# Six local attention layers with the layer loop, and the attention loops inside it, written out on four of five engines

## The chip, the cores and the metric

The kernel runs on one NeuronCore of a Trainium2 chip. The metric is the device time of one execution in microseconds. Five engines work on their own instruction queues and meet at semaphores: TensorE (PE in the profile, with its weight loads as PEld), VectorE (DVE), ScalarE (ACT), GpSimd (POOL) and SyncE (SP), which only issues transfers here.

## The reference, cut to what matters

The input x is 2 sequences of 1024 tokens by 256 channels, in float32. Four stages are added to it in turn: cross-attention to a context of 77 tokens, a feed-forward block with ternary weights, a second (causal) cross-attention, and a stack of six local layers. The change touches the last stage only:

```python
for i in range(DEPTH):                      # DEPTH = 6, HEADS = 16, DIM_HEAD = 64
    x = attn_layer(shift_tokens(x), Wqkv[i], q_scale[i], k_scale[i], Wo[i]) + x
    x = ffn_layer(shift_tokens(x), ln_g[i], ln_b[i], W1[i], b1[i], W2[i], b2[i]) + x
```

shift_tokens takes the second half of the channels from the token before. attn_layer projects q, k and v (16 heads of 64), normalises and rotates q and k, lets each window of 64 tokens attend to itself and to the window before it, and projects back. ffn_layer is layer norm, a projection to two parts of 682, a gated GELU and a projection back.

## The kernel before, in words

The six layers are in local_layers. The residual x stays in on-chip memory in a tile called stream, as 8 tiles of 128 tokens for each of the 2 sequences. Each engine has its own program, written out by hand, and every engine's run_layer(layer, final) has the same two parts:

- *Attention* over 16 items, an item being one tile of one sequence. The helper attention() writes start, two items, a middle part of twelve items (tiles_of, four items at a time, three times) and the last two items. With straight=True the middle part is written three times; without, it is a loop of three turns. Before the change only TensorE has straight=True. GpSimd doesn't use attention(): it does tile 0 (both sequences) and then a loop of seven turns over tiles 1 to 7, rotate_tile (L1296).
- *Feed-forward* over 8 tiles (both sequences together). The helper feed_forward() writes tile 0, a loop of six turns over tiles 1 to 6 (L1079) and tile 7, on all engines.

Around run_layer each engine, SyncE among them, has `Fori(0, depth - 1)`, a loop of five turns for layers 0 to 4 with final=False, and behind it `Fori(depth - 1, depth)`, a loop of one turn for layer 5 with final=True. The branch of the first is at L2077 on TensorE, L1577 on VectorE, L1794 on ScalarE, L1338 on GpSimd and L1211 on SyncE.

In a loop the loop variable is a register of the engine. Counts for semaphores (item.this, layer_tiles, loads) are then worked out with register instructions at run time (snap), and a place in a tile is addressed through a register (bass.ds). With a Python integer the same lines give constants.

The order at a layer's end matters here. TensorE, in the step of tile 7, turns the first item's xs (L1806) for the next layer, then does the output products of the tile (L2065 to L2067). The next layer's start turns the second item's xs (L1806), waits for the weights, projects queries (L1813 to L1815), waits for VectorE's xT_split of the second item (the subtraction L1427, called split_xT) and so on. VectorE, at the end of the layer, adds the products to stream (L1560), splits Wo (L1440) and, in the next layer's start, does split_xT of the second item. SyncE loads the xs of each item from stream (L1118, L1120 and L1122, three transfers a piece) and reloads weights for the next layer; it waits for TensorE's transposes of the same xs buffer.

The first row maximum of an item, L1398 on VectorE (twice an item, one for each half of the heads), comes behind the item's scores. From there probs L1401 (subtraction), exponential L1651 on ScalarE, transposes L1829 on TensorE, copy L1656 on ScalarE and the value products L1886 on TensorE follow.

Of the kernel before, what the change touches and what calls it, by code (L numbers as in the profile page):

```python
# [32 lines left out]
TILES = TOKENS // P  # L33
# [849 lines left out]
def local_layers(nc, stream, ident, early, attn_w, ffn_w, rope_tables, depth, kept, out):  # L883
# [12 lines left out]
    with counters, ctx:  # L896
# [165 lines left out]
        def items(engine, layer_tiles, two, tiles):  # L1062

            first = engine.snap(layer_tiles + two * 2)
            count = [first] + [engine.snap(first + n) for n in range(1, tiles + 1)]
            return [AttentionItem(seq, two * 2 + b, count[b], count[b + 1], b % 2)
                    for b in range(tiles) for seq in range(SEQS)]
# [17 lines left out]
        def attention(engine, layer_tiles, start, step, straight=False):  # L1085


            these = items(engine, layer_tiles, 0, 2)
            start(these[0], these[1])
            step(None, these[0], these[1], these[2])  # L1090
            step(these[0], these[1], these[2], these[3])
            def tiles_of(two):
                these = items(engine, layer_tiles, two, 4)
                for i in range(2, 6):
                    step(these[i - 1], these[i], these[i + 1], these[i + 2])

            if straight:
                for two in range(TILES // 2 - 1):
                    tiles_of(two)
            else:  # L1100
                with engine.Fori(0, TILES // 2 - 1) as two:
                    tiles_of(two)
            these = items(engine, layer_tiles, TILES // 2 - 1, 2) + [None] * 2
            for i in range(2, 4):
                step(these[i - 1], these[i], these[i + 1], these[i + 2])
            return these[3]
# [111 lines left out]
        def _(pool):  # L1218
# [18 lines left out]
            def refine_norms(i, seq, norms_before):  # L1237

                cols = slice(i * HEADS, (i + 1) * HEADS)
                s, y, z = sums[seq][:, cols], inverse[seq][:, cols], newton[:]  # L1240
                pool.tensor_tensor(z, y, y, ALU.mult).then_inc(norm_step[i][seq], 1)  # L1241
                pool.wait_ge(norm_step[i][seq], norms_before + 1)
                pool.tensor_tensor(z, z, s, ALU.mult).then_inc(norm_step[i][seq], 1)
                pool.wait_ge(norm_step[i][seq], norms_before + 2)
                pool.tensor_tensor(z, three[:], z, ALU.subtract).then_inc(norm_step[i][seq], 1)
                pool.wait_ge(norm_step[i][seq], norms_before + 3)
                pool.tensor_tensor(y, y, z, ALU.mult).then_inc(norm_step[i][seq], 1)

            def add_rotated(i, seq, this):

                pool.wait_ge(cos_done[i][seq], this)
                pool.tensor_tensor(rot[i][:], rot[i][:], sin_part[i][:], ALU.add).then_inc(rotated[i][seq], 1)  # L1252

            def scale_by_norms(i, seq, this, norms):

                inv = inverse[seq][:, i * HEADS:(i + 1) * HEADS].rearrange("p (h o) -> p h o", o=1)
                pool.wait_ge(norm_step[i][seq], norms)
                pool.wait_ge(rotated[i][seq], this)
                pool.tensor_tensor(rot[i][:], rot[i][:], inv.to_broadcast([P, HEADS, HD]), ALU.mult)\  # L1259
                    .then_inc(normed[i][seq], 1)  # L1260
# [17 lines left out]
            def run_layer(layer, final):  # L1278
                layer_tiles = pool.snap(layer * TILES + 1)
                def rotate_tile(t, before, adds_first_keys=True):  # L1280
                    this = pool.snap(before + 1)
                    norms_before = pool.snap(before * NORM_OPS)
                    norms = pool.snap(this * NORM_OPS)
                    for seq in range(SEQS):
                        add_rotated(0, seq, this)
                        pool.wait_ge(seeded[0][seq], this)
                        refine_norms(0, seq, norms_before)
                        scale_by_norms(0, seq, this, norms)
                        pool.wait_ge(seeded[1][seq], this)
                        refine_norms(1, seq, norms_before)  # L1290
                        if seq or adds_first_keys:
                            add_rotated(1, seq, this)
                        scale_by_norms(1, seq, this, norms)

                rotate_tile(0, layer_tiles, adds_first_keys=False)
                with pool.Fori(1, TILES) as t:  # L1296
                    rotate_tile(t, pool.snap(layer_tiles + t))

                def inverse_stds(before, this):
                    for seq in range(SEQS):  # L1300
                        inverse_std(pool, moments[seq], epsilon[:], half_power[:], rstd[seq][:], moments_ready[seq],
                                    xn_ready[seq], rstd_step[seq], before, this)

                def start(before, this):
                    pieces = pool.snap(layer * 2 + 1)
                    inverse_stds(before, this)
                    second = pool.snap(this + 1)

                    pool.wait_ge(w1_hi_done, layer + 1)
                    for f in FORDER[::2]:  # L1310
                        lo, raw, hi = [part.rearrange("p (c s n) -> p c s n", c=KC, s=2)[:, :, :, f * FS:min(FF, f * FS + 2 * FS)]
                                       for part in (w1_lo_cols[:, :], fw[:, 0:W1_COLS], w1_hi_cols[:, :].bitcast(F32))]
                        pool.tensor_tensor(lo, raw, hi, ALU.subtract).then_inc(w1_lo_done, 1)

                    inverse_stds(this, second)
                    lead = 4 * DIM
                    pool.wait_ge(w2_hi_done, layer + 1)
                    pool.tensor_tensor(w2_lo_cols[:, 0:lead], w2_cols[:, 0:lead], w2_hi_cols[:, 0:lead].bitcast(F32),
                                       ALU.subtract).then_inc(w2_lo_done, 1)

                    pool.wait_ge(w2_lo_done, pieces)
                    pool.tensor_tensor(w2_lo_cols[:, lead:], w2_cols[:, lead:], w2_hi_cols[:, lead:].bitcast(F32),
                                       ALU.subtract).then_inc(w2_lo_done, 1)

                def step(t, before, this, following):
                    if following is not None:
                        if not isinstance(t, int):
                            inverse_stds(this, following)
                    elif not final:
                        pool.wait_ge(attn_w_loaded, (layer + 2) * DMA)  # L1330
                        pool.wait_ge(tables_loaded, (layer + 2) * DMA)
                        scale_tables()
                    if not final:
                        weights_lo(bass.ds(t * SPLIT, SPLIT), stage, this)

                feed_forward(pool, layer_tiles, start, step)

            with pool.Fori(0, depth - 1) as layer:  # L1338
                run_layer(layer, False)
            with pool.Fori(depth - 1, depth) as layer:  # L1340
                run_layer(layer, True)

        @block.vector
        def _(dve):
# [100 lines left out]
            def run_layer(layer, final):  # L1445
                layer_tiles = dve.snap(layer * TILES + 1)
# [70 lines left out]

                    dve.tensor_tensor(x_lo[:], source, x_hi[:].bitcast(F32), ALU.subtract).then_inc(xnT_split, 1)  # L1518

                last_item = attention(dve, layer_tiles, start, step)  # L1520

                def start(before, this):
                    pass
# [50 lines left out]

                feed_forward(dve, layer_tiles, start, step)

            with dve.Fori(0, depth - 1) as layer:  # L1577
                run_layer(layer, False)
            with dve.Fori(depth - 1, depth) as layer:
                run_layer(layer, True)  # L1580

        @block.scalar
        def _(act):
# [93 lines left out]
            def run_layer(layer, final):  # L1677
                act.preload_act_table_set("natural_log_exp_and_others")
                layer_tiles = act.snap(layer * TILES + 1)
# [79 lines left out]
                    act.wait_ge(hidden_ready[1], before * 2)  # L1759
                    act.activation(x_hi[:], out, ACT.Copy).then_inc(xnT_copied, 1)  # L1760

                attention(act, layer_tiles, start, step)
                act.preload_act_table(ACT.Gelu)

                def start(before, this):
# [25 lines left out]

                feed_forward(act, layer_tiles, start, step)

            with act.Fori(0, depth - 1) as layer:  # L1794
                run_layer(layer, False)
            with act.Fori(depth - 1, depth) as layer:
                run_layer(layer, True)

        @block.tensor
        def _(pe):  # L1800
# [273 lines left out]

                feed_forward(pe, layer_tiles, start, step)

            with pe.Fori(0, depth - 1) as layer:  # L2077
                run_layer(layer, False)
            with pe.Fori(depth - 1, depth) as layer:
                run_layer(layer, True)  # L2080


def begin(nc, stream, ident, early, cross, bit_raw, x, context, xattn, head_rows, causal, bit_w, rope, band, attn_w):
# [169 lines left out]
```

## Time and profile before

| | |
|---|---|
| median of 3 runs | 3259.44 us (3254.63 to 3261.66) |
| profiled execution | 3259.04 us |
| its span | 3256.8 us |
| mean granted share of TensorE's clock | 0.981 |
| TensorE busy | 3012.4 us, 92% |
| VectorE busy | 2241.6 us, 69% |
| ScalarE busy | 1729.2 us, 53% |
| GpSimd busy | 1315.2 us, 40% |
| first row maximum of layer 0 | at 478.6 us |

The span runs from the first to the last instruction; the profiled time has some 2 us around it. The local layers take it from about 440 us on. In rows of a timeline the two numbers are start and duration in us, and the brackets give idle time of the engine before the instruction and who ended it; "issue" means that the profile shows no wait for it. In rows of one source line the three numbers are shortest, median and longest duration in ns, then first and last start in us. A q behind an engine's name is its sequencer: register steps, branches and issues of transfers.

### The profile page before, as it was taken

The page shows a single profiled execution, that of the slowest core. Times are in us where ns is not written, and L with a number is a line of the kernel's source. Part 1 is how long each engine was busy: PE and PEld are TensorE (multiplying, and loading weights), DVE is VectorE, ACT ScalarE, POOL GpSimd, SP SyncE. Part 2 cuts the span into 40 slices and gives each one's busy share as a digit, 9 for nine tenths or more (in the row PEclk, how much of TensorE's full clock was granted, in tenths as well). Part 3 has the DMA queues.
Part 4 walks back from the last instruction along what each step waited for, and adds up shares of the span by engine and source line. Part 5 has one row for each costly group of instructions (what it writes and reads, how often), then busy time and mean ns, then how long its engine had stood idle before and what let it go on. Part 6 is the DMA issues. An engine that isn't in the chain of part 4 may idle for free.

```text
span 3256.8 us, 80492 instructions
## 1 busy us (share of the span) xinstructions
PE 3012.4 (92%) x31026; PEld 2621.6 (80%) x31034; DVE 2241.6 (69%) x3552; ACT 1729.2 (53%) x2726; POOL 1315.2 (40%) x1677
## 2 busy tenths in 40 slices
PE   6867959999989999989999999999899999999999
PEld 5645848887978888978888878889788889888889
DVE  5785757777567776577776677775677775677765
ACT  3654535555555555555555555555555555555554
POOL 1022334445244444244444344443344452444440
PEclk8998989999999999999999999999999999999999
DMA  3000010001210001110002200012100012100011
GB/s 132 5 36 2 16 47 21 21 20 36 58 55 21 21 19 54 47 48 21 21 20 61 67 21 21 21 31 58 59 21 21 21 34 63 51 19 21 21 34 49
DMA packets 85790, 115.09 MB, mean 35 GB/s; under 512 B 13036, under 2 KB 70906, under 8 KB 82170
## 3 DMA queue, kind: packets, MB, share of 16 engines
q1 hardware_dynamic: 72570, 67.98, 6.9%
q10 hardware_dynamic: 12928, 42.91, 5.2%
q8 instruction: 221, 3.62, 0.5%
q14 instruction: 71, 0.58, 0.1%
HBM read 55.93 MB, written 4.19 MB: 18 GB/s over the span
## 4 chain that ended last, share of the span: by engine, by line
PE 52%; DVE 17%; issue 7%; ACT 6%; POOL 2%; DMA 2%; SPq 1%; DVEq 0%; ACTq 0%; POOLq 0%
PE pair L1829 11%; DVE top L1398 6%; DVE sums L1387 4%; PE pair L1930 3%; DVE probs L1401 3%; PE pair L1932 3%; PE pair L1931 3%; PE pair L1886 3%; ACT probs L1651 3%; PE pair L1813 3%; PE pair L1815 3%; PE pair L1870 3%; PE pair L1814 3%; PE small L1835 3%; PE small L1837 3%
## 5 line engine op out<-in xcount | busy, mean ns | idle before, releaser
L1252 POOL TENSOR_TENSOR rot<-rot,sin_part 128x1024 f32<-128x1024 f32 x186 | 443.5, 2385 | 457.6 <-DVE rot L1372 457.4
L1651 ACT ACTIVATE probs<-probs 128x1024 f32<-128x1024 f32 x192 | 203.3, 1059 | 331.3 <-DVE probs L1401 331.3
L1259 POOL TENSOR_TENSOR rot<-rot,inverse 128x1024 f32<-128x1024 f32 x192 | 365.9, 1906 | 20.9
L1930 PE MATMUL pair<-x_hi,w_hi 128*114 128x256 f32 (+1 forms) x1152 | 329.9, 286 | 7.8 <-DVE x_lo L1518 7.6
L1932 PE MATMUL pair<-x_hi,w_lo 128*114 128x256 f32 (+1 forms) x1152 | 324.7, 282 | 0.0
L1931 PE MATMUL pair<-x_lo,w_hi 128*114 128x256 f32 (+1 forms) x1152 | 323.9, 281 | 0.0
L1813 PE MATMUL pair<-wqkv_hi,x_hi 128*128 128x512 f32 x768 | 320.6, 417 | 2.9 <-DVE rot L1372 2.9
L1815 PE MATMUL pair<-wqkv_hi,x_lo 128*128 128x512 f32 x768 | 302.8, 394 | 0.0
L1814 PE MATMUL pair<-wqkv_lo,x_hi 128*128 128x512 f32 x768 | 300.8, 392 | 0.0
L1602 ACT ACTIVATE work<-pair 128x1024 f32<-128x1024 f32 x186 | 189.2, 1017 | 161.9 <-PE pair L1815 161.9
L1398 DVE TENSOR_REDUCE top<-pair 128x8 f32<-128x1024 f32 x192 | 234.2, 1220 | 51.7 <-PE pair L1871 47.1
L1656 ACT ACTIVATE probsT<-pair 128x1024 f32<-128x1024 f32 x192 | 196.5, 1024 | 125.0 <-PE pair L1829 125.0
L1241 POOL TENSOR_TENSOR newton<-inverse 128x16 f32<-128x16 f32 x192 | 41.6, 217 | 530.0 <-ACT inverse L1613 530.0
L1886 PEld LDWEIGHTS pair<-V,probsT 128*64 128x64 f32 x3072 | 193.4, 137 | 74.6 <-issue 53.6
L1401 DVE TENSOR_TENSOR probs<-pair,top 128x1024 f32<-128x1024 f32 x192 | 235.1, 1225 | 8.6
L1886 PE MATMUL pair<-V,probsT 128*64 128x65 f32 x3072 | 217.6, 224 | 24.8 <-ACT probsT L1656 24.6
L1829 PE MATMUL pair<-ident,rot 128*128 128x128 f32 x1536 | 208.6, 280 | 32.2 <-DVE rot L1372 17.1
L1372 DVE TENSOR_TENSOR rot<-pair,layer_tables 128x1024 f32<-128x1024 f32 x192 | 233.9, 1218 | 0.0
L1776 ACT ACTIVATE work<-pair,fw 114x256 f32<-114x256 f32 (+1 forms) x288 | 133.0, 470 | 188.1 <-PE pair L1932 188.0
L1829 PE MATMUL pair<-ident,probs 128*128 128x128 f32 x1536 | 206.7, 278 | 27.1 <-ACT probs L1651 22.8
L1835 PE MATMUL small<-wo_hi,oT_hi 128*128 128x256 f32 x768 | 229.8, 299 | 0.0
L1361 DVE TENSOR_TENSOR sin_part<-pair,layer_tables 128x512 f32<-128x512 f32 x192 | 131.7, 686 | 141.5 <-ACT work L1602 141.5
(251 smaller groups left out, 9087.2 us busy)
## 6 DMA issues: line engine op xcount, KB each, us to landing
V<-V ACTq DMA_DIRECT2D x96, 260.0 KB, 2.9
probs<-in_attn_w SPq DMA_DIRECT2D x40, 384.0 KB, 3.2
fw<-in_ffn_w ACTq DMA_DIRECT2D x6, 2140.0 KB, 9.1
xs<-stream SPq DMA_DIRECT2D x192, 64.0 KB
xs<-stream SPq DMA_DIRECT2D x192, 63.5 KB
attn_rest<-in_attn_w SPq DMA_DIRECT2D x6, 1152.0 KB, 5.3
layer_tables<-in_rope SPq DMA_DIRECT2D x6, 1024.0 KB, 5.7
bit_raw<-in_bit_w SPq DMA_DIRECT2D x3, 1024.0 KB, 12.5
```

What stands on the lines that cost most here:

```text
L1252: pool.tensor_tensor(rot[i][:], rot[i][:], sin_part[i][:], ALU.add).then_inc(rotated[i][seq], 1)
L1259: pool.tensor_tensor(rot[i][:], rot[i][:], inv.to_broadcast([P, HEADS, HD]), ALU.mult)\
L1398: dve.tensor_reduce(top[:, cols], scores, AXIS_X, ALU.max).then_inc(top_ready[half][seq], 1)
L1401: dve.tensor_tensor(probs[:, half], scores, top[:, cols].rearrange("p (h o) -> p h o", o=1) .to_broadcast([P, HALF, P]), ALU.subtract).the ...
L1813: mm(out, hi[:, c, :], w_hi[:, c, :], start=(c == 0), stop=False)
L1814: mm(out, hi[:, c, :], w_lo[:, c, :], start=False, stop=False)
L1815: final = mm(out, lo[:, c, :], w_hi[:, c, :], start=False, stop=(c == KC - 1))
L1829: final = tr(pairs[g][:, c // 4, (c % 4) * P:(c % 4 + 1) * P], rows[:, c * P:(c + 1) * P], ident[:])
L1886: mm(out[0:WINDOW, :], probsT[half][:, at, 0:WINDOW], V[seq][1 - b][:, head, :], start=True, stop=True)
L1930: mm(out, w1_hi[:, c, at:at + n], x_hi[:, c, :, :], start=(c == 0), stop=False)
L1931: mm(out, w1_hi[:, c, at:at + n], x_lo[:, c, :, :], start=False, stop=False)
L1932: last = mm(out, w1_lo[:, c, at:at + n], x_hi[:, c, :, :], start=False, stop=(c == KC - 1))
```

## The change

On TensorE, VectorE, ScalarE and GpSimd the two layer loops become a Python loop, so that six layers are written one behind the other with the layer as a constant. VectorE's and ScalarE's attention gets straight=True, and GpSimd's loop over tiles 1 to 7 becomes a Python loop. feed_forward keeps its loop on every engine. SyncE keeps both layer loops and all its inner loops. No compute instruction, semaphore or transfer is added or removed.

```diff
@@ gpsimd, run_layer
                 rotate_tile(0, layer_tiles, adds_first_keys=False)
-                with pool.Fori(1, TILES) as t:
+                for t in range(1, TILES):
                     rotate_tile(t, pool.snap(layer_tiles + t))
@@ gpsimd, vector, scalar and tensor, each with its own engine
-            with pool.Fori(0, depth - 1) as layer:
-                run_layer(layer, False)
-            with pool.Fori(depth - 1, depth) as layer:
-                run_layer(layer, True)
+            for layer in range(depth):
+                run_layer(layer, layer == depth - 1)
@@ vector
-                last_item = attention(dve, layer_tiles, start, step)
+                last_item = attention(dve, layer_tiles, start, step, straight=True)
@@ scalar
-                attention(act, layer_tiles, start, step)
+                attention(act, layer_tiles, start, step, straight=True)
```

## Rows read from the trace of the kernel before

**Rows 1.** The page: busy time of each engine, and the chain by engine.
```profile
PE 3012.4 (92%) x31026; PEld 2621.6 (80%) x31034; DVE 2241.6 (69%) x3552; ACT 1729.2 (53%) x2726; POOL 1315.2 (40%) x1677
...
PE 52%; DVE 17%; issue 7%; ACT 6%; POOL 2%; DMA 2%; SPq 1%; DVEq 0%; ACTq 0%; POOLq 0%
```

**Rows 2.** Waits of TensorE over the span: us in total, times, longest us.
```profile
PE small L1806 <- issue: 7.2, 4, 2.0
```

**Rows 3.** Row maxima L1398, one layer each: min/median/max ns, first to last start.
```profile
L1398 DVE TENSOR_REDUCE top<-pair x32: 1210/1224/1226, 478.6 to 801.5; 128x8 f32<-128x1024 f32 x32
...
L1398 DVE TENSOR_REDUCE top<-pair x32: 1211/1224/1226, 945.5 to 1268.4; 128x8 f32<-128x1024 f32 x32
...
L1398 DVE TENSOR_REDUCE top<-pair x32: 1210/1224/1226, 1413.1 to 1735.9; 128x8 f32<-128x1024 f32 x32
...
L1398 DVE TENSOR_REDUCE top<-pair x32: 1212/1224/1226, 1881.1 to 2203.9; 128x8 f32<-128x1024 f32 x32
...
L1398 DVE TENSOR_REDUCE top<-pair x32: 1210/1224/1226, 2348.0 to 2670.9; 128x8 f32<-128x1024 f32 x32
...
L1398 DVE TENSOR_REDUCE top<-pair x32: 1212/1221/1226, 2812.8 to 3134.7; 128x8 f32<-128x1024 f32 x32
```

**Rows 4.** Output products L2065 of a layer's last tile, layers 0 to 4.
```profile
L2065 PE MATMUL small<-w_hi,hidden_hi x12: 279/279/357, 916.2 to 920.2; 114*128 114x256 f32 x10, 113*128 113x256 f32 x2
...
L2065 PE MATMUL small<-w_hi,hidden_hi x12: 279/279/355, 1383.1 to 1387.0; 114*128 114x256 f32 x10, 113*128 113x256 f32 x2
...
L2065 PE MATMUL small<-w_hi,hidden_hi x12: 276/276/355, 1850.5 to 1854.3; 114*128 114x256 f32 x10, 113*128 113x256 f32 x2
...
L2065 PE MATMUL small<-w_hi,hidden_hi x12: 276/276/356, 2318.7 to 2322.5; 114*128 114x256 f32 x10, 113*128 113x256 f32 x2
...
L2065 PE MATMUL small<-w_hi,hidden_hi x12: 279/279/363, 2785.2 to 2789.2; 114*128 114x256 f32 x10, 113*128 113x256 f32 x2
```

**Rows 5.** Layer loop branch: TensorE over the span, VectorE at edge 0/1.
```profile
L2077 PEldq COMPARE_BRANCH  x5: 78/3472/3864, 918.5 to 2787.9; - x5
...
L1577 DVEq COMPARE_BRANCH  x1: 56/56/56, 921.5 to 921.5; - x1
L1577 DVEq FUSED_REGOPS  x1: 63/63/63, 927.4 to 927.4; - x1
```

**Rows 6.** Branches of inner loops: feed-forward (L1079), VectorE's attention (L1101).
```profile
L1079 PEldq COMPARE_BRANCH  x36: 83/215/233, 846.2 to 3245.2; - x36
...
L1101 DVEq COMPARE_BRANCH  x2: 56/64/72, 1067.0 to 1152.1; - x2
...
L1101 DVEq FUSED_REGOPS  x2: 139/139/139, 1067.3 to 1152.4; - x2
```

**Rows 7.** Timeline at edge 0/1 (TensorE, VectorE), then at edge 4/5 (VectorE).
```profile
922.34 0.44 PE L1806 MATMUL small<-ident,xs 128*128 128x128 f32 x2 [1.65 <-issue]
...
927.59 0.42 DVE L1427 TENSOR_TENSOR x_lo<-small,x_hi 128x256 fp32r<-128x256 f32 x1 [3.65 <-issue]
...
2792.89 0.42 DVE L1427 TENSOR_TENSOR x_lo<-small,x_hi 128x256 fp32r<-128x256 f32 x1
```

**Rows 8.** Stops before transposes L1806 in attention (us, times): layer 1, layer 5.
```profile
  issue: 3.8, 13
...
  issue: 3.1, 13
```

**Rows 9.** Longest waits of TensorE in attention of layer 1.
```profile
PE pair L1886 <- ACT probsT L1656: 4.2, 15, 1.1
PE pair L1829 <- ACT probs L1651: 3.6, 9, 1.8
```

**Rows 10.** The page: the larger instruction queue: packets, MB, share of 16 engines.
```profile
q8 instruction: 221, 3.62, 0.5%
```

**Rows 11.** SyncE's issues (timeline) and one landing (chain), edge 0/1.
```profile
914.28 2.49 SPq L1122 DMA_DIRECT2D xs<-stream  x1
...
911.81 4.04 DMA xs<-stream
```

More of the change, by code:

```diff
@@ L1575, in run_layer @@
                 feed_forward(dve, layer_tiles, start, step)
[L1577 to L1580, printed above, removed]
+            for layer in range(depth):
+                run_layer(layer, layer == depth - 1)
         @block.scalar
@@ L1792, in run_layer @@
                 feed_forward(act, layer_tiles, start, step)
[L1794 to L1797, printed above, removed]
+            for layer in range(depth):
+                run_layer(layer, layer == depth - 1)
         @block.tensor
@@ L2075, in run_layer @@
                 feed_forward(pe, layer_tiles, start, step)
[L2077 to L2080, printed above, removed]
+            for layer in range(depth):
+                run_layer(layer, layer == depth - 1)
 def begin(nc, stream, ident, early, cross, bit_raw, x, context, xattn, head_rows, causal, bit_w, rope, band, attn_w):
```

## The prediction

> **What bounds the kernel now.** First the page: TensorE is busy for 92% of the span, VectorE for 69%, ScalarE for 53%, GpSimd for 40% [rows 1]. So an edit pays only where it lets TensorE start something sooner; an instruction less on VectorE, ScalarE or GpSimd is worth nothing by itself. The chain that ended last says the same: 52% of it is TensorE, and 7% is "issue", time for which no waited-for work is found [rows 1]. The change touches control flow alone, so issue time is what I look for.
>
> Then TensorE's waits over the whole span: among them are four stops before the input transposes at L1806 that end in "issue", 7.2 us in total, 2.0 at most [rows 2]. Four is the number of back edges of the layer loop: layers 0 to 4 run in it, layer 5 stands in a second loop of one turn.
>
> That second loop is the key. The profiled kernel already holds two forms of a layer on one chip: five turns with the layer in a register, entered (after the first) by a jump back, and one copy entered by falling through. Its TensorE code has one more thing in common with what the change makes: it does no register work in attention. Two series of rows measure the difference.
>
> **(a) From the first feed-forward output product (L2065) of a layer's last tile to the first row maximum (L1398) of the next layer** [rows 3, 4]: 945.5 - 916.2 = 29.3 us, 1413.1 - 1383.1 = 30.0, 1881.1 - 1850.5 = 30.6, 2348.0 - 2318.7 = 29.3 over the four back edges, and 2812.8 - 2785.2 = 27.6 where layer 5 is entered by falling through.
>
> **(b) From the first to the last row maximum of a layer's attention** [rows 3]: 322.9, 322.9, 322.8, 322.8 and 322.9 us in layers 0 to 4, 321.9 in layer 5.
>
> **What happens at a back edge.** On TensorE's queue the branch of the layer loop takes 3472 ns, against 78 ns where it is not taken [rows 5]. On VectorE the branch is short, but the next instruction of the loop (the register step of L1577) begins at 927.4 after a branch at 921.5, 5.9 us [rows 5]. These are not waits for a semaphore. The short loops don't do this: the branch of TensorE's feed-forward loop takes at most 233 ns, and VectorE's attention loop goes on 0.3 us after its branch [rows 6]. I read the long ones as fetching code that is no longer held. The Trainium skill says this (Runtime: NRT & Kernel Launch, Instruction fetch mechanics): a taken branch to a place outside the window of code that an engine holds must fetch it before it goes on, whereas code in sequence is fetched ahead. The trace agrees, with 3472 against 78 ns.
>
> What it costs the work: at the edge 0 to 1 TensorE stands 1.65 us before the second transpose pair, and VectorE 3.65 us before x_lo, which TensorE needs for the second item's projection [rows 7]. In the fall-through VectorE's row for the same x_lo, at 2792.89, has no idle time before it [rows 7].
>
> **The change, part by part.**
> 1. *Four back edges go* on TensorE, VectorE, ScalarE and GpSimd. By (a): 29.3 + 30.0 + 30.6 + 29.3 - 4 x 27.6 = 8.8 us. All four engines' stalls are in that one difference, which is why I do not add 3.5 and 5.9. I start (a) behind the xs transposes on purpose. Those wait for a load by SyncE, and SyncE keeps its loop.
> 2. *The layer number becomes a constant*, and with it the counts that TensorE computes in registers ahead of a wait, such as `loads` before the transposes at L1806. The 13 stops there sum to 3.8 us in layer 1 and to 3.1 in layer 5, where `layer` is the constant of a loop of one turn [rows 8]. By (b): 1.0 + 1.0 + 0.9 + 0.9 + 1.0 = 4.8 us over five layers; 0.7 a layer of it is seen at L1806, and I take the rest along because the pair of rows is of the same code.
> 3. *VectorE's and ScalarE's attention loops become straight*: 12 back edges each of 0.3 us [rows 6]. Nothing: layer 5 still has these loops and its items are as fast, because TensorE sets their pace: its two largest waits in a layer's attention are 4.2 and 3.6 us of 322.9 [rows 3, 9]. If that cover were gone, 12 x 0.3 = 3.6 us would be the whole.
> 4. *GpSimd's tile loop becomes straight*: 7 turns and so 6 back edges a layer, which I bound by VectorE's 0.3 us each [rows 6]. Nothing, as GpSimd is idle for 60% of the span [rows 1]; without that cover 36 x 0.3 = 10.8 us. TensorE's two largest waits don't name it [rows 9].
> 5. *More code to stream.* No row has VectorE running a whole attention straight. The nearest is TensorE, which already streams straight attention: its queue has most of the instruction packets, 221 of them, in 0.5% of the DMA engines' time [rows 10]. VectorE, ScalarE and GpSimd will fetch more than now, at a rate far below TensorE's (3552, 2726 and 1677 instructions against 31026 [rows 1]). Bounds: nothing, or one stall like VectorE's 5.9 us in each layer, 35 us; I take nothing, since TensorE at its much denser stream shows none and VectorE's first pass over layer 5's copy shows none at 2792.89 [rows 7].
> 6. *Feed-forward loops and SyncE are kept*; TensorE's branch there stays at 0.2 us [rows 6]. Nothing. The queues keep their order; no DMA or wait is moved or added.
> 7. *Entry of layer 0* and the end after layer 5: no back edge there before. Nothing.
>
> Sum: 8.8 + 4.8 = 13.6 us off. The profiled execution took 3259.0 us (span 3256.8 and 2.2 around it), so 3245.4; its time is 0.4 below the median of 3259.44, and I forecast **3245.5 us**.
>
> **Late next.** SyncE: it issues the last piece of the second sequence's xs at 914.28 [rows 11]. The same kind of transfer issued at 911.81 landed after 4.04 us [rows 11], so this one should be there by 918.4. TensorE, without its 1.65 us, would want it at 920.7 in place of 922.34 [rows 7]. That leaves 2.3 us of slack. The transposes of the first xs lie ahead of the start of (a), so whatever SyncE's own back edge costs them stays as it is.
>
> **Rivals.**
> *A. SyncE takes the stall over.* Its back edge stays, its loads come later than in the fall-through from which (a) takes 27.6, and TensorE waits for them. Against it: the 2.3 us of slack. Deciding point: a landing more than 2.3 us later than the rows make it. Then some or all of the 8.8 us is not got, and the time is 3246 to 3254.3 (3259.0 - 4.8).
> *B. Slower: a kept loop begins to refetch.* Every feed-forward loop now stands six times at other addresses. If one comes to lie so that its start is dropped while its end runs, each of its 5 turns back pays what the layer loop pays. For VectorE that is 5 x 5.9 = 29 us in one layer, giving 3275; for TensorE, with 1.65 of 3.47 us uncovered, 5 x 1.65 = 8 us a layer, which takes two layers to pass the gain (3262). It decides from one layer on VectorE, or two on TensorE. (The stalls of part 5's upper bound, 35 us, are counted in this rival's chance too.) The same page of the Trainium skill has engines hold only two blocks of code and fetch ahead in sequence, which is what such a case would need. Against it: the loops of this kernel, at all their places, do not show it: of TensorE's 36 feed-forward branches none is over 233 ns, and VectorE's attention loop, four items long, is held [rows 6].
> *C. More gained.* VectorE's and ScalarE's register steps turn out to be in the chain that ends TensorE's 4.2 us of waits for probsT and 3.6 us for probs in a layer [rows 9]. If a fifth of them goes in six layers, 9 us more, 3236. Against: these are waits behind full-size operations of both engines, and no row shows an idle engine in between; for: those register steps stand in all six layers, so (b) can't have seen them go.
> *D. No effect*, because the stalls are made up later: (a) and (b) would have to be lost again within a layer in which TensorE has hardly any idle time. It speaks against it that layer 5 keeps its lead.
>
> **Numbers.** Forecast as it stands (3241 to 3250): 0.68. A: 0.13. B: 0.07. C: 0.09. D: 0.03. Range 3237 to 3254: low by C in part, and by the largest edge (30.6 - 27.6 = 3.0 us) four times with (b), 16.8 us; high by A. About 0.87 of the chance is within. What a measurement can tell from no change is 0.2%, 6.5 us: faster means under 3252.9. Nearly all of the forecast, C and most of A are there: 0.86 faster, 0.08 same, 0.06 slower.
>
> **What would show it.** In the new profile: (a) near 27.6 us (28.1 if SyncE adds half a microsecond) and (b) near 321.9 at all layers; no "issue" stop before L1806 of 1.65 us or L1427 of 3.65 at a layer's start; feed-forward branches still at 0.2 us; more instruction packets. Wrong: a new "DMA xs<-stream" wait at L1806 (A), "issue" stops inside feed-forward tiles (B), layers under 321 us (C), or new "issue" stops in VectorE's or ScalarE's attention at one place of the code (part 5).

## The result, and the profile after

The changed kernel takes **3234.68 us** (median; 3229.90 to 3235.55), the kernel before 3258.27 us in the same comparison (3254.63 to 3263.05): 0.9924 of the time, interval 0.9914 to 0.9935, so 23.6 us less. Forecast were 13.6 us less and a range down to 3237.0. The direction holds; the size is outside the range.

The page of the changed kernel, which answers to [rows 1] and [rows 10] (busy time of each engine, instruction queues, the chain by engine):

```profile
PE 3009.7 (93%) x31026; PEld 2627.7 (81%) x31034; DVE 2233.8 (69%) x3552; ACT 1728.9 (53%) x2726; POOL 1314.2 (41%) x1677
q8 instruction: 211, 3.46, 0.4%
q14 instruction: 82, 0.67, 0.1%
PE 53%; DVE 16%; issue 6%; ACT 6%; POOL 2%; DMA 1%; SPq 1%; DVEq 0%; ACTq 0%; POOLq 0%
```

The engines do the same operations as before, the same number of times, and TensorE's busy time hardly moves (3009.7 for 3012.4 us). What went is time between operations. The two instruction queues hold 293 packets; before they held 292.

The row maxima of each layer (L1396 now) answer to [rows 3]: first and last start.

```profile
L1396 DVE TENSOR_REDUCE top<-pair x32: 1209/1220/1226, 478.4 to 799.2; 128x8 f32<-128x1024 f32 x32
...
L1396 DVE TENSOR_REDUCE top<-pair x32: 1211/1220/1226, 2790.0 to 3111.2; 128x8 f32<-128x1024 f32 x32
```

Attention takes 320.8, 320.8, 320.9, 320.9, 320.7 and 321.2 us in the six layers. The forecast was 321.9 in each, so all six are under it.

The windows of the changed kernel, each from a layer's first output product in the last tile (L2059, [rows 4]) to the next layer's first row maximum. The columns are the stretch, its length, each engine's busy time and operations (PE, PEld, DVE, ACT, POOL), TensorE's granted clock (1.00 is 2.4 GHz, 0.50 is 1.2 GHz), the share of the DMA engines and GB/s:

```profile
913.90:940.10 26.20, 22.28 (x156) 19.00 (x158) 18.15 (x21) 13.18 (x20) 13.28 (x13) 0.93 0.32 107
1375.70:1403.10 27.40, 22.25 (x152) 18.53 (x154) 18.16 (x22) 13.22 (x20) 13.27 (x13) 0.94 0.32 105
1839.00:1865.20 26.20, 22.28 (x156) 18.99 (x159) 18.15 (x21) 13.25 (x20) 13.27 (x13) 0.93 0.33 107
2300.70:2328.10 27.40, 22.24 (x152) 18.53 (x154) 18.15 (x22) 13.18 (x20) 13.27 (x13) 0.94 0.32 105
2763.70:2790.00 26.30, 22.38 (x153) 19.02 (x156) 18.15 (x21) 13.45 (x20) 13.27 (x13) 0.94 0.32 107
```

The same windows of the kernel before:

```profile
916.20:945.50 29.30, 21.41 (x156) 17.50 (x158) 18.26 (x22) 13.07 (x20) 13.27 (x13) 1.00 0.30 99
1383.10:1413.10 30.00, 22.72 (x155) 18.70 (x158) 18.36 (x22) 13.07 (x19) 13.29 (x13) 0.94 0.30 97
1850.50:1881.10 30.60, 23.80 (x153) 19.68 (x156) 18.19 (x21) 13.06 (x19) 13.28 (x13) 0.89 0.30 95
2318.70:2348.00 29.30, 21.20 (x152) 17.27 (x155) 18.23 (x21) 13.07 (x19) 13.29 (x13) 1.00 0.31 99
2785.20:2812.80 27.60, 23.67 (x157) 20.00 (x159) 18.32 (x23) 13.54 (x20) 13.27 (x13) 0.88 0.31 103
```

The edges are 26.2 to 27.4 us now, where I had forecast 27.6. The last row before is the one that I took as the price of an edge without a back edge, and it is the one with the lowest granted clock, 0.88. A fall-through edge at full clock takes 26.1 us (measured below).

So the 23.1 us between the two spans (3256.8 - 3233.7) lie here:

| stretch | before, us | after, us | difference |
|---|---|---|---|
| up to the first row maximum | 478.6 | 478.4 | -0.2 |
| attention, six layers | 1936.2 | 1925.3 | -10.9 |
| last row maximum to first output product, six layers | 113.0 | 114.9 | +1.9 |
| feed-forward tiles, six layers | 572.8 | 571.9 | -0.9 |
| five edges | 146.8 | 133.5 | -13.3 |
| after the last output product's start | 9.6 | 9.9 | +0.3 |

The waits over the span of the changed kernel (us in total, times, longest). In that list the four stops of the input transposes that ended in "issue" [rows 2] are gone, and VectorE's before x_lo (L1425, L1427 before) have nearly gone. And a wait has shrunk that I had not counted:

```profile
DVE x_lo L1425 <- issue: 0.3, 1, 0.3
...
PE pair L1823 <- ACT probs L1647: 11.4, 7, 1.8
```

The same two rows of the kernel before ([rows 9] showed layer 1's part of the second):

```profile
DVE x_lo L1427 <- issue: 15.6, 4, 4.3
...
PE pair L1829 <- ACT probs L1651: 22.8, 55, 1.8
```

TensorE waited for probs 55 times, and 7 times now. In layer 1 the small stops before the transposes sum to 2.9 us in 13, where [rows 8] had 3.8. TensorE's feed-forward branches are as short as in [rows 6]:

```profile
L1079 PEldq COMPARE_BRANCH  x36: 76/215/225, 844.0 to 3221.8; - x36
```

### The profile page after: what moved, and what is told of

Its sections match the earlier page's. It is cut to its first block, busy times and chain, and to the rows that moved or that the text cites. A ratio compares the mean times of both kernels' runs of the same rounds, so it can differ in the third digit from the quotient of the medians.

```text
span 3233.7 us, 78922 instructions
## 1 busy us (share of the span) xinstructions
PE 3009.7 (93%) x31026; PEld 2627.7 (81%) x31034; DVE 2233.8 (69%) x3552; ACT 1728.9 (53%) x2726; POOL 1314.2 (41%) x1677
## 4 chain that ended last, share of the span: by engine, by line
PE 53%; DVE 16%; issue 6%; ACT 6%; POOL 2%; DMA 1%; SPq 1%; DVEq 0%; ACTq 0%; POOLq 0%
PE pair L1823 11%; DVE top L1396 6%; PE pair L1924 4%; DVE sums L1385 3%; PE pair L1926 3%; PE pair L1925 3%; DVE probs L1399 3%; PE pair L1880 3%; PE pair L1807 3%; PE pair L1809 3%; PE pair L1808 3%; ACT probs L1647 3%; PE pair L1864 3%; PE small L1831 3%; PE small L1829 3%
## 5 line engine op out<-in xcount | busy, mean ns | idle before, releaser
L1647 ACT ACTIVATE probs<-probs 128x1024 f32<-128x1024 f32 x192 | 203.3, 1059 | 320.8 <-DVE probs L1399 320.5
L1396 DVE TENSOR_REDUCE top<-pair 128x8 f32<-128x1024 f32 x192 | 234.1, 1219 | 54.2 <-PE pair L1865 54.2
L1880 PE MATMUL pair<-V,probsT 128*64 128x65 f32 x3072 | 218.6, 224 | 24.2 <-ACT probsT L1652 24.2
L1772 ACT ACTIVATE work<-pair,fw 114x256 f32<-114x256 f32 (+1 forms) x288 | 133.0, 469 | 188.8 <-PE pair L1926 188.7
L1359 DVE TENSOR_TENSOR sin_part<-pair,layer_tables 128x512 f32<-128x512 f32 x192 | 131.7, 686 | 137.2 <-ACT work L1598 137.2
```

The costliest lines, as they stand in the source:

```text
L1396: dve.tensor_reduce(top[:, cols], scores, AXIS_X, ALU.max).then_inc(top_ready[half][seq], 1)
L1880: mm(out[0:WINDOW, :], probsT[half][:, at, 0:WINDOW], V[seq][1 - b][:, head, :], start=True, stop=True)
```

## The experiments

All times are medians; the kernel before took 3257.7 to 3258.6 us beside them. Attention, edges and layer ends were read in each kernel's profile as above (us, summed over layers or edges). Two profiles of nearly the same code differ by up to 2 us in the edges, as e6 (133.0) and e7 (131.3) show beside the changed kernel:

| kernel | time | attention | edges | layer ends |
|---|---|---|---|---|
| before | 3258.3 | 1936.2 | 146.8 | 113.0 |
| after | 3234.7 | 1925.3 | 133.5 | 114.9 |
| e1, inner loops alone | 3251.6 | 1932.6 | 144.8 | 113.0 |
| e2, layer loops alone | 3237.0 | 1930.8 | 131.7 | 113.6 |
| e3, before without one VectorE step | 3251.2 | 1931.3 | 145.5 | 112.7 |
| e4, TensorE's layer loop back | 3246.7 | 1929.0 | 143.5 | 113.6 |
| e5, VectorE's layer loop back | 3249.1 | 1928.9 | 145.2 | 114.2 |
| e10, TensorE and VectorE alone | 3239.4 | 1931.0 | 133.6 | 112.8 |

**e1, only the inner loops.** On the kernel before, the attention loops of VectorE and ScalarE and the tile loop of GpSimd are written out; all layer loops stay.

```diff
-                with pool.Fori(1, TILES) as t:
+                for t in range(1, TILES):
@@ vector
-                last_item = attention(dve, layer_tiles, start, step)
+                last_item = attention(dve, layer_tiles, start, step, straight=True)
@@ scalar
-                attention(act, layer_tiles, start, step)
+                attention(act, layer_tiles, start, step, straight=True)
```

> The kernel before with only the inner loops of VectorE, ScalarE and GpSimd written out; the layer stays in a register. Theory now (the gain in attention is register steps, not branches): VectorE still computes its counts in registers, x_lo of every other item stays 0.105 us late, the back edges of the layer loop stay: 3258 us, within 2 us of before. Rival (the turns of the inner loops cost time): 6 to 7 us faster than before, 3252 us.

Measured: 3251.59 us, ratio 0.9979 (0.9970 to 0.9988), so 6.1 us less. Row maxima of layer 5, and VectorE's register step for x_lo (L1425) in layer 1:

```profile
L1398 DVE TENSOR_REDUCE top<-pair x32: 1211/1220/1226, 2806.2 to 3127.0; 128x8 f32<-128x1024 f32 x32
...
L1425 DVEq ALU_OP  x7: 45/45/45, 946.5 to 1200.8; - x7
```

Layer 5 falls from 321.9 [rows 3] to 320.8 us; layers 0 to 4 fall by 0.5 each, to 322.4. The expectation had no gain here and missed. In layer 5 the layer number was a constant already; with the inner loop gone, the item number is one too, and x_lo has no register step left on VectorE there (its sequencer has 14 waits for L1426 in that layer and no step). In layers 0 to 4 the layer is still in a register, and the steps before x_lo stay.

Most of the 0.5 us in those layers is another register step of VectorE, for the count that the subtraction behind the row maximum (L1401) waits for. In layer 1 of the kernel before it stands in the third, seventh, eleventh and fifteenth item, the first of each turn of the loop and the first of the last two; in e1 the same line has 32 waits and no step:

```profile
L1400 DVEq ALU_OP  x4: 40/40/45, 988.6 to 1243.9; - x4
```

With the step the subtraction starts 1.35 us after the row maximum (kernel before), without it 1.26 us (changed kernel, same item):

```profile
987.33 1.23 DVE L1398 TENSOR_REDUCE top<-pair 128x8 f32<-128x1024 f32 x1 [0.29 <-PE pair L1871]
988.68 1.23 DVE L1401 TENSOR_TENSOR probs<-pair,top 128x1024 f32<-128x1024 f32 x1
```

```profile
981.70 1.23 DVE L1396 TENSOR_REDUCE top<-pair 128x8 f32<-128x1024 f32 x1 [0.26 <-PE pair L1865]
982.96 1.22 DVE L1399 TENSOR_TENSOR probs<-pair,top 128x1024 f32<-128x1024 f32 x1
```

Four such steps make 0.36 us a layer. A further 2.0 us of the difference is at the edges, no more than two such profiles can differ by, though VectorE's stops before x_lo there sum to 6.3 us in place of 15.6 (see e5).

**e2, only the layer loops.** The changed kernel with the three inner loops put back (e1's diff the other way round).

> The changed kernel with the inner loops of VectorE, ScalarE and GpSimd put back; only the layers are written out. Theory now: the attention of every layer is near 321.9 us, as layer 5 of the kernel before (VectorE's counts are in registers again, TensorE's are constants), the layer edges are as in the changed kernel: 3234.7 + 6.6 = 3241 us. Rival (layers written out are the whole effect): 3235 us.

Measured: 3237.00 us, ratio 0.9933 (0.9919 to 0.9947), so 2.3 us more than the changed kernel, from comparisons whose intervals overlap, and 4 us less than expected. The trace separates them better. Row maxima in layer 1:

```profile
L1396 DVE TENSOR_REDUCE top<-pair x32: 1211/1220/1226, 943.0 to 1264.9; 128x8 f32<-128x1024 f32 x32
```

Attention takes 321.9 us here, exactly what the prediction's (b) asked for, and 320.8 in the changed kernel. That is 5.5 us over six layers from the inner loops, which the shorter edges and layer ends of e2 partly hide in the total. The rows show where they are. From an item's first row maximum to its second, e2 takes 0.20 us longer in the third, seventh and eleventh item of a layer and 0.11 us in the fifth, ninth and thirteenth, and nothing in the others. That is 0.93 us a layer in layers 0 to 4, and over six layers it leaves 0.3 us of the difference for all else: the turns of the loops themselves, and the inner loops of ScalarE and GpSimd. In the six items VectorE has a register step before x_lo; in the three with 0.20 it has the step of e1 as well. So the 5.5 us are VectorE's register steps. The window of one edge of e2, with TensorE at full clock throughout:

```profile
2766.40:2792.50 26.10, 20.95 (x156) 17.55 (x159) 18.16 (x22) 13.55 (x20) 13.27 (x13) 1.00 0.33 108
```

Four of e2's five edges take 26.1 us. A back edge at full clock takes 29.3 (two rows of the windows before), so one costs 3.2 us there, not the 1.7 that the first of my four differences made it.

**e3, one register step less.** Before x_lo, VectorE waits for two semaphores, each against a count that it works out in a register. The second wait is implied by the first: ScalarE's copy, for which the first wait is, has itself waited for the same count of v_ready (L1586). On the kernel before:

```diff
                 dve.wait_ge(xT_copied[seq], item.this)
-                dve.wait_ge(v_ready[seq], item.before * 2)
                 dve.tensor_tensor(xT_lo[seq], x_bank.rearrange("p (c n) -> p c n", c=KC),
```

> The kernel before without VectorE's second wait ahead of x_lo (v_ready; the ScalarE copy that the first wait is for has waited for it already), so without the register steps that compute its count. All loops stay. Theory now: x_lo of every other item comes 0.1 us sooner and TensorE's wait for probs of the second half goes, 8 items x 0.11 us x 6 layers = 5 to 7 us faster than before: 3252 us. Rival (those steps are not on the path; the inner loops or the code fetch made the difference): 3258 us.

Measured: 3251.22 us, ratio 0.9982 (0.9973 to 0.9991), so 6.5 us less (interval 2.9 to 8.8 us) for one wait, and its step of 45 ns that stands before every second item's x_lo. Between the profiled executions attention falls by 4.9 us, 0.7 to 1.0 a layer, and the edges by 1.3. Row maxima in layer 1 and TensorE's wait for probs over the span:

```profile
L1398 DVE TENSOR_REDUCE top<-pair x32: 1211/1220/1226, 943.4 to 1265.4; 128x8 f32<-128x1024 f32 x32
...
PE pair L1828 <- ACT probs L1650: 13.4, 10, 1.8
```

The 55 stops for probs became 10. The mechanism can be seen in VectorE's timeline. In the kernel before, in every second item, x_lo starts 0.20 us after the small operation ahead of it (1033.80 - 1033.60):

```profile
1033.60 0.18 DVE L1390 TENSOR_TENSOR sums<-sums,smallest 128x16 f32<-128x16 f32 x1
1033.80 0.42 DVE L1427 TENSOR_TENSOR x_lo<-small,x_hi 128x256 fp32r<-128x256 f32 x1
```

In the changed kernel it starts after 0.09:

```profile
1006.47 0.18 DVE L1388 TENSOR_TENSOR sums<-sums,smallest 128x16 f32<-128x16 f32 x1
1006.56 0.42 DVE L1425 TENSOR_TENSOR x_lo<-small,x_hi 128x256 fp32r<-128x256 f32 x1
```

There are two steps of 45 ns, one for each wait (L1425 and L1426). They run on VectorE's own sequencer while the operation ahead of x_lo runs, but that one is only 0.18 us long and does not cover them both; e3 takes one away. The row maximum behind x_lo is then 0.1 us late, and with it the exponential and TensorE's turn of probs. No row of VectorE shows a wait there, which is why I found nothing. The sequencer's rows in layer 1, before and after:

```profile
L1426 DVEq ALU_OP  x7: 45/45/45, 949.2 to 1203.9; - x7
```

```profile
L1424 DVEq EVENT_SEMAPHORE  x14: 21/21/21, 943.8 to 1217.7; - x14
```

The waits stay; the steps are gone. e3 takes a wait and its step out together; that the step is what costs rests on this pair of rows and on layer 5 of e1, where the wait stays and the step goes.

**e4 to e7, one engine's layer loop back.** Each is the changed kernel with this on one engine (here TensorE), inner loops written out:

```diff
-            for layer in range(depth):
-                run_layer(layer, layer == depth - 1)
+            with pe.Fori(0, depth - 1) as layer:
+                run_layer(layer, False)
+            with pe.Fori(depth - 1, depth) as layer:
+                run_layer(layer, True)
```

*TensorE.* 

> The changed kernel with TensorE's layer loop put back; the other engines are as changed. Theory now: TensorE's register steps return (0.95 us x 5 layers = 4.8) and its branch of 3.5 us returns with 1.65 us uncovered at 4 edges (6.6): 3246 us. Rival (one engine's back edge costs the whole 3.1 us an edge): 3252 us.

Measured: 3246.70 us, ratio 0.9965 (0.9951 to 0.9978), 12.0 us more than the changed kernel. The branch of its loop (L2071) and its waits:

```profile
L2071 PEldq COMPARE_BRANCH  x5: 78/3387/3604, 914.1 to 2774.9; - x5
```

```profile
PE small L1800 <- issue: 6.8, 4, 1.8
```

Both are those of [rows 2, 5] again. Edges cost 10.0 us more, attention 3.8. Three of the four back edges took 28.2 to 28.4 us and one 31.1, with two low stretches of the clock in it. The 3.8 us lie from an item's second row maximum to the next item's first, where e2 and the changed kernel differ little: TensorE's register steps and VectorE's cost at different places.

*VectorE.* 

> The changed kernel with VectorE's layer loop put back, its attention stays straight; the other engines are as changed. Theory now: the register steps ahead of x_lo return in layers 0 to 4 (1.1 us x 5 = 5.5, of which the first kernel of these experiments showed that half may come back) and VectorE's 5.9 us back edge alone delays rot, for which TensorE waits 2.8 us at each layer start already, so most of an edge's 3.2 us: 3234.7 + 5.5 + 4 x 3 = 3252 us. Together with TensorE's loop alone (12.0 us) that is more than the whole change, because one edge's stalls overlap. Rival (the stall of the edge is TensorE's own; VectorE's is hidden): 3238 to 3240 us.

Measured: 3249.05 us, ratio 0.9969 (0.9958 to 0.9980), 14.4 us more. The edge 0 to 1, on its sequencer and in its timeline:

```profile
L1575 DVEq COMPARE_BRANCH  x1: 56/56/56, 918.0 to 918.0; - x1
L1575 DVEq FUSED_REGOPS  x1: 63/63/63, 924.5 to 924.5; - x1
```

```profile
918.45 2.29 DVE L1438 TENSOR_TENSOR wo_lo<-attn_rest,wo_hi 128x2048 fp32r<-128x2048 f32 x1
924.68 0.42 DVE L1425 TENSOR_TENSOR x_lo<-small,x_hi 128x256 fp32r<-128x256 f32 x1 [3.95 <-issue]
```

The next instruction comes 6.5 us after the branch; 2.3 us of it are covered by the wo_lo subtraction, 3.95 are not. In the changed kernel x_lo starts 2.2 us after wo_lo (919.15 and 921.35), with nothing between the two.

Edges cost 11.7 us more, attention 3.6. The two engines' edges, 10.0 and 11.7 us, add to more than the whole 13.3: TensorE's stall is mostly over before VectorE's ends. VectorE's alone makes the edge as late as both (29.4 us at full clock for 29.3), TensorE's alone some two thirds of that (28.2 to 28.4). That the stalls do not add is what (a) assumed. But the stall has no fixed size. From VectorE's branch to its next instruction it is 5.9 to 6.5 us in the kernel before, 3.0 to 4.7 us in e1 and 3.0 to 4.4 us in e3, though those keep all layer loops; four of their eight back edges took 28.1 to 28.6 us. So the 3.2 us an edge hold for the kernel before. Why one step less changes the stall is not shown.

*ScalarE.* 

> The changed kernel with ScalarE's layer loop put back. Theory now: ScalarE's back edge (2.6 us after the branch) falls under its own copies and table load, its register steps are in no chain: 3235 us, within 2 us. Rival (any engine's back edge costs): 3245 us.

Measured: 3234.07 us, ratio 0.9925 (0.9911 to 0.9938), no difference to the changed kernel. Its stall is there, 2.6 us between the branch (L1790, at 914.8) and the next instruction (917.4), but hidden.

*GpSimd.* 

> The changed kernel with GpSimd's layer loop put back (its tile loop stays written out, so a layer of it is longer than before). Theory now: GpSimd waits there for VectorE's first rot and loses nothing: 3235 us, within 2 us. Rival: the first rot addition is late and TensorE's wait for it grows: 3238 us or more.

Measured: 3234.72 us, ratio 0.9929 (0.9915 to 0.9943), no difference either. GpSimd's jump back over its whole layer hardly stalls: the next instruction comes 0.27 to 0.31 us after the branch here, and 0.26 to 0.27 us in the kernel before.

**e10, only the two engines that matter.** The layer loops of TensorE and VectorE written out on the kernel before, all else as it was.

```diff
-            with dve.Fori(0, depth - 1) as layer:
-                run_layer(layer, False)
-            with dve.Fori(depth - 1, depth) as layer:
-                run_layer(layer, True)
+            for layer in range(depth):
+                run_layer(layer, layer == depth - 1)
@@ tensor
-            with pe.Fori(0, depth - 1) as layer:
-                run_layer(layer, False)
-            with pe.Fori(depth - 1, depth) as layer:
-                run_layer(layer, True)
+            for layer in range(depth):
+                run_layer(layer, layer == depth - 1)
```

> The kernel before with the layers written out on TensorE and VectorE alone; ScalarE, GpSimd, SyncE and all inner loops as before. Theory now (only these two engines' back edges and TensorE's register steps are on the path; VectorE's counts stay in registers because of its inner loop): as the second kernel of these experiments, 3237 us. Rival (ScalarE's or GpSimd's code fetch holds an edge once the others don't): 3245 us or more.

Measured: 3239.41 us, ratio 0.9942 (0.9929 to 0.9956): 18.6 us of the gain of about 23.6. Attention is e2's (1931.0 for 1930.8 us), and the edges are the changed kernel's (133.6 for 133.5).

**e8, a large transfer later.** Looking for what is left, I found a wait in every layer but the last that both kernels have. In the second feed-forward interval of the changed kernel, VectorE waits for the second sequence's rows:

```profile
827.19 0.43 DVE L1461 BATCH_NORM_STATS2 stats<-xs 128x6 f32<-128x256 f32 x1 [2.40 <-DMA xs<-stream]
```

SyncE issues those rows behind the next layer's Wo and scales, a transfer of 1152 KB:

```profile
815.75 0.34 SPq L1196 DMA_DIRECT2D attn_rest<-in_attn_w  x1
816.45 0.89 SPq L1118 DMA_DIRECT2D xs<-stream  x1
```

On the changed kernel, the loads of one more tile go ahead of it (the diff is cut at the dots):

```diff
                 load_next_tile(0, first, second, 1, 2)
                 if not final:
+                    load_next_tile(1, sp.snap(first + 1), sp.snap(first + 2), 2, 3)
                     for seq in range(SEQS):
...
-                    with sp.Fori(1, TILES - 1) as t:
+                    with sp.Fori(2, TILES - 1) as t:
```

> The changed kernel with SyncE's transfer of the next layer's Wo and scales (1152 KB) moved behind the loads of feed-forward tile 2 in layers 0 to 4. In the changed kernel's trace tile 3 takes 14.8 to 15.0 us and the others 13.47, and VectorE waits 2.4 us for xs just behind that transfer. If the transfer is what delays xs: 5 x 1.4 = 7 us faster, 3228 us. Rival (the wait only moves to the next tile): 3235 us.

Measured: 3227.61 us, ratio 0.9903 (0.9888 to 0.9919), 7.1 us less than the changed kernel, with intervals that just overlap; the two profiles have 6.6 us of it in the feed-forward tiles (571.9 and 565.3). The same operation has no wait:

```profile
823.58 0.43 DVE L1462 BATCH_NORM_STATS2 stats<-xs 128x6 f32<-128x256 f32 x1
```

The second interval of tiles takes 13.47 us in all layers, as the others do; it took 14.5 to 15.0 in layers 0 to 4.

**e9, SyncE written out too.** e8, and on SyncE the layer loops, the loop over rows and the tile loop as Python ranges (only the layer loops are shown).

```diff
...
-            with sp.Fori(0, depth - 1) as layer:
-                run_layer(layer, False)
-            with sp.Fori(depth - 1, depth) as layer:
-                run_layer(layer, True)
+            for layer in range(depth):
+                run_layer(layer, layer == depth - 1)
```

> The kernel with the later transfer of the run before, and SyncE's layers and inner loops written out too. If SyncE's back edge and register steps are what makes the last feed-forward tile 13.65 us in place of 13.3 (its first xs arrives late): 4 x 0.35 = 1.4 us faster than that run, 3226 us. Rival (it isn't SyncE): 3227.6 us. The two are close to what the runs can tell apart; the rows of the last tile decide.

Measured: 3224.52 us, ratio 0.9898 (0.9883 to 0.9913), 3.1 us less than e8, with intervals that overlap. In the traces the last interval of tiles goes from 13.7 to 13.3 us in layers 0 to 3 and does not change in layer 4, so about 1.6 us are placed; the rest is not. It is the fastest version that was run, 10.2 us below the changed kernel.

## Why the prediction was wrong in size

Two terms of the sum failed: part 3, put at nothing, and (a), which was too small.

- **What bounds the kernel, and where the stalls are.** Right. TensorE's busy time is unchanged, and the gain is where it can start sooner.
- **Back edges (a), forecast 8.8 us: right in mechanism, mis-sized.** Measured 13.3, of which 12.1 at the four back edges and 1.3 at the fifth, which had no back edge; profiles scatter by up to 2 us here. The 27.6 us were not the price of a clean edge. They hold 6.8 us in which TensorE was granted half its clock. The fall-through edge of the kernel before, cut where the clock falls and rises:

```profile
2785.20:2803.00 17.80, 15.69 (x89) 13.41 (x87) 14.10 (x18) 9.10 (x15) 7.04 (x7) 1.00 0.40 143
2803.00:2809.80 6.80, 6.10 (x22) 5.15 (x22) 4.20 (x5) 3.03 (x5) 6.23 (x6) 0.50 0.19 39
```

  At full clock it is 26.1 (e2), so 3.2 us an edge and 12.8 for four, if the back edges too are taken at full clock (29.3). The windows have the clock as a column, and I compared times without reading it. The sum after, 133.5, is 3.0 above 5 x 26.1, as two edges have a low stretch that costs 1.3 each; before, low stretches were in 30.0, 30.6 and 27.6. The part of the clock is read from rows and was not tried by itself: the fall-through out of a loop took 27.4 to 27.8 us in all five kernels that have one on TensorE or VectorE (before, e1, e3, e4, e5), each time with a low stretch, and never ran at full clock.
- **Constants (b), forecast 4.8 us: right.** With the inner loops kept (e2), attention falls by 5.4 us. Putting back TensorE's layer loop alone costs attention 3.8 (e4); the rest are steps of VectorE that need the layer number alone.
- **Part 3, VectorE's and ScalarE's attention loops, "Nothing": wrong.** This is the step that failed. Measured 5.5 us. I costed the 12 back edges, and not the register steps that the item number in a register forces on VectorE. I took layer 5 as proof that such loops are free, as its items are no slower, but layer 5 has the loop too, and with it VectorE's step, so (b) could not show it. The sequencer's row for that step in layer 5 of the kernel before, six in all:

```profile
L1426 DVEq ALU_OP  x6: 45/45/45, 2858.2 to 3070.3; - x6
```

  Attention takes 1930.8 us in e2 and 1925.3 in the changed kernel, and the difference stands in the items with VectorE's register steps, before x_lo and before L1401 (e2); the turns of the loops, which I had costed, have at most 0.3 us. e3 shows that one wait before x_lo and its step cost 4.9 us of the kernel before's attention.
- **Rival C** named this place, at a chance of 0.09: "VectorE's and ScalarE's register steps turn out to be in the chain". Its price of 9 us was too high but its mechanism was right; that its time, 3236 us, lies near the measured one is luck, as the 3.5 us too much in it offset most of the 4.5 us that (a) had too little; "layers under 321 us (C)" is what the profile shows in five of six. My reason against, that no row shows an idle engine, was no reason: two steps of 45 ns behind an operation of 0.18 us make the next one late without a wait that the rows name.
- **GpSimd and ScalarE at nothing, parts 3 and 4:** right for their layer loops (e6, e7). Their inner loops were only tried together with VectorE's (e1, e2), and e2's rows leave at most 0.3 us for them.
- **More code, part 5, and rival B:** almost no cost seen. The forecast of more instruction packets missed (293 for 292), and the larger queue takes 0.4% of the DMA engines' time for 0.5% [rows 10]. TensorE's feed-forward branches stay under 0.23 us. The Trainium skill says this of long code (Runtime: NRT & Kernel Launch, Instruction fetch mechanics): code in sequence is fetched ahead, and crossing from one block to the next is mostly hidden. The trace agrees: in a whole layer written straight VectorE has no stop like its 3.65 us [rows 7]; over the span x_lo stands 0.3 us for "issue". That one stop, at 3004.66 in layer 5, is a sign that the prediction had named, "issue" in VectorE's attention at one place of the code. It makes layer 5 the slowest (321.2 us), and it is in every kernel whose VectorE runs layers and attention straight (e4, e6, e7, e8, e9) and in none of the others. Whether it is a fetch of code is not shown.
- **Rival A** did not happen. TensorE waits 0.18 us for SyncE's rows at 913.69, ahead of the start of (a), and no wait at an edge grew.
- **Rival D** in small: the ends of the layers took 1.9 us more. In the 19.4 us behind the last row maximum, three of the six windows before hold a stretch of low clock, and all six after (granted clock 0.91 to 0.94; layer 0 had 1.00 before and 0.91 after). This was observed and not tried by itself.

The sum, with measured terms: 13.3 for the edges, 5.4 for the constants and 5.5 for the inner loops are 24.2 us; 1.9 given back at the layer ends, 0.9 gained in the tiles and 0.1 lost at the two ends of the kernel leave 23.1, the difference of the two spans. The range was too narrow because the unknown of the edge was bounded upward by the largest difference alone, 3.0 us, with the same low-clock row under it, and part 3 by nothing.

## What to carry to other kernels

Before one edge is taken as the reference for another, read the granted clock of both: a clean pair is needed, or the difference holds the clock. A wait against a count in a register costs its step where nothing long runs meanwhile, behind a short operation or behind a wait for the engine's own last result, on an engine that paces the bound one; look at the sequencer's rows of that line, since the engine's own rows show no idle time. And when a copy of the code is used as a control, list what it still shares with the old form: what both have, it can't price.

## What the runs showed of the hardware

- A jump back over the whole layer stalls three engines, each for a time of its own: TensorE's branch takes 3.3 to 3.6 us (e4), VectorE's next instruction comes after 5.9 to 6.7 us (e5), ScalarE's after 2.4 to 2.9 us (e6). GpSimd's comes after 0.3 us (e7). Only what no operation covers counts: at the edge 0 to 1 1.7 us on TensorE, 3.95 on VectorE and nothing on the others.
- VectorE's stall is not a constant of the loop: with one wait and its step less in the same loop it was 3.0 to 4.4 us (e3) in place of 5.9 to 6.5.
- A register step of 45 ns before every second item's x_lo, with its wait, was worth 0.7 to 1.0 us a layer (e3), because it and the step ahead of it make x_lo 0.1 us late in each of those items. A step of 40 ns between the row maximum and the subtraction that needs it makes the subtraction 0.09 us late (e1).
- TensorE's granted clock fell to 0.50 during waits or soon after them. In the kernel before it had stood 2.81 us for VectorE when it began again at 2803.70, within the low stretch that begins at about 2803.0:

```profile
2803.70 0.69 PE L1829 MATMUL pair<-ident,rot 128*128 128x128 f32 x2 [2.81 <-DVE rot L1372]
```

  Such a stretch is not always paid for. In the changed kernel, edge 0 to 1 has a granted clock of 0.93 and takes 26.2 us, edge 1 to 2 has 0.94 and takes 27.4. In the first the clock is low from 932.3 to 935.7; in the second from 1399.9 to 1403.3, just ahead of the row maximum:

```profile
932.30:935.70 3.40, 3.35 (x12) 3.06 (x13) 3.37 (x4) 1.78 (x3) 3.21 (x3) 0.50 0.07 15
1399.90:1403.30 3.40, 3.27 (x46) 2.52 (x50) 0.22 (x1) 0.47 (x2) 0.20 (x1) 0.50 0.08 22
```

  In the first, eight transposes of rot take 1.97 us in place of 1.09, but behind them TensorE has no wait for GpSimd. At full clock (e2, edge 4 to 5) it stands 1.23 us there, so the slow stretch fills a wait that would be there anyway:

```profile
932.35 1.97 PE L1823 MATMUL pair<-ident,rot 128*128 128x128 f32 x8 [2.81 <-DVE rot L1370]
```

```profile
2784.87 1.09 PE L1823 MATMUL pair<-ident,rot 128*128 128x128 f32 x8 [2.81 <-DVE rot L1370]
2788.58 1.06 PE L1823 MATMUL pair<-ident,rot 128*128 128x128 f32 x8 [1.23 <-POOL rot L1259]
```
